# Attention weights as the larger of two products of per-node exponentials, with three buffers of masked products

## What was changed

exp(leaky_relu(f1 + f2)) is the larger of exp(f1 + f2) and exp(0.2 f1 + 0.2 f2), which is exp(0.2 f2) times the larger of exp(f1) exp(0.8 f2) and exp(0.2 f1). The exponentials of f1 are made once per core as rows, those of f2 once per node as columns; VectorE's one instruction per chunk now multiplies where it added, and its result is the weight. The factor exp(0.2 f2) of a node is put on its projected row (`whe`, 129 wide, with the column of ones that sums the weights) by ScalarE. The masked products have three buffers, the scaled rows beyond the own tiles three. The weight has two buffers, written by VectorE and read by GpSimd. For the last chunk the maxima and minima of `far_parts` come behind the masked product.

```diff
-            def exponentials(c, last):
-                if c >= 2:
-                    act.wait_ge(prob_ready, c - 1)
-                for i, cols in enumerate(pieces(c, last)):
-                    act.wait_ge(score_ready, c + 1 + i)
-                    nc.scalar.activation(weight[:, c % 2, cols], score[:, c % 2, cols], ACT.Exp,
-                                         bias=f2a[:, c:c + 1]).then_inc(exp_ready, 1)
+            def scale_rows(c):
+
+                act.wait_ge(wh_copied, c + 1)
+                if c >= OT + WHES:
+                    act.wait_ge(prob_used, c - OT - WHES + 1)
+                nc.scalar.activation(whe[:, row_slot(c)], whs[:, c], ACT.Copy, scale=e2a[:, c:c + 1]).then_inc(row_scaled, 1)
...
-                nc.scalar.activation(f2a[:, c:c + 1], f2_ps, ACT.Copy, scale=ALPHA)
-                nc.scalar.activation(f2_more[:, c:c + 1], f2_ps, ACT.Copy, scale=1 - ALPHA).then_inc(f2_ready, 1)
+                nc.scalar.activation(e2_more[:, c:c + 1], f2_ps, ACT.Exp, scale=1 - ALPHA).then_inc(e2_ready, 1)
+                nc.scalar.activation(e2a[:, c:c + 1], f2_ps, ACT.Exp, scale=ALPHA)
...
-                    nc.scalar.activation(f1_rows[:], f1_rows_ps, ACT.Copy)
-                    nc.scalar.activation(f1a_rows[:], f1_rows_ps, ACT.Copy, scale=ALPHA).then_inc(f1_rows_ready, 1)
+                    nc.scalar.activation(e1_rows[:], f1_rows_ps, ACT.Exp)
+                    nc.scalar.activation(e1a_rows[:], f1_rows_ps, ACT.Exp, scale=ALPHA).then_inc(e1_rows_ready, 1)
...
             def masked(c, last):
-                pool.wait_ge(exp_ready, c + 1)
+                pool.wait_ge(weight_ready, c + 1)
                 pool.wait_ge(mask_ready, c + 1)
                 if c < OT:
                     pool.wait_ge(own_summed, OT)
-                elif c >= OT + 2:
-                    pool.wait_ge(prob_used, c - OT - 1)
+                elif c >= OT + PROBS:
+                    pool.wait_ge(prob_used, c - OT - PROBS + 1)
...
             def attend(c, first, last):
                 pe.wait_ge(prob_ready, c + 1)
+                pe.wait_ge(row_scaled, c + 1)
...
-                    mm = nc.tensor.matmul(att_ps(t), prob_of(c)[:, t * P:(t + 1) * P], whs[:, c, :],
+                    mm = nc.tensor.matmul(att_ps(t), prob_of(c)[:, t * P:(t + 1) * P], whe[:, row_slot(c), :],
...
             def scores(c, last):
-                dve.wait_ge(f2_ready, c + 1)
-                dve.wait_ge(f1_rows_ready, 1)
+                dve.wait_ge(e2_ready, c + 1)
+                dve.wait_ge(e1_rows_ready, 1)
                 if c >= 2:
-                    dve.wait_ge(exp_ready, c - 1)
+                    dve.wait_ge(prob_ready, c - 1)
                 for cols in pieces(c, last):
-                    nc.vector.scalar_tensor_tensor(score[:, c % 2, cols], f1_rows[:, cols], f2_more[:, c:c + 1],
-                                                   f1a_rows[:, cols], ALU.add, ALU.max).then_inc(score_ready, 1)
+                    nc.vector.scalar_tensor_tensor(weight[:, c % 2, cols], e1_rows[:, cols], e2_more[:, c:c + 1],
+                                                   e1a_rows[:, cols], ALU.mult, ALU.max).then_inc(weight_ready, 1)
                 if c == last:
-                    far_parts(last)
-                    dve.wait_ge(exp_ready, c + 2)
+                    dve.wait_ge(weight_ready, c + 2)
...
                     nc.vector.tensor_tensor(prob_of(c)[:, cols], weight[:, c % 2, cols], mask[:, c, cols],
                                             ALU.mult).then_inc(prob_end_ready, 1)
+                    far_parts(last)
```

More of the change, by code:

```diff
@@ L81 @@
 CAUGHT_UP = 6
+PROBS = 3
+WHES = 3
 OWN_FRONT, OWN_FRONTS = 10, 1
@@ L146, in build @@
         offset = sb("offset", [P, OT], F32)
[L147 to L151, removed]
+        e_rows = sb("e_rows", [P, 2, OWN], F32)
+        e1_rows, e1a_rows = e_rows[:, 0], e_rows[:, 1]
+        e2_more = sb("e2_more", [P, NT], F32)
+        e2a = sb("e2a", [P, NT], F32)
+        whe = sb("whe", [P, OT + WHES, HW], F32)
+        weights = sb("weights", [P, 2 + PROBS, OWN], F32)
+        weight, prob = weights[:, 0:2], weights[:, 2:2 + PROBS]
         f_ends = sb("f_ends", [P, 4], F32)
@@ L192, in build @@
         number = a01t.rearrange("p s w -> p (s w)").bitcast(F16)[:, 0:P * NK].rearrange("p (m t) -> p m t", t=NK)
-        early = weights.rearrange("p k s i -> p (k s i)").bitcast(F16)
+        early = weights.rearrange("p k i -> p (k i)").bitcast(F16)
         at_row = early[:, 0:P * NK].rearrange("p (m t) -> p m t", t=NK)
-        at_chunk = early[:, P * NK:(P + NK) * NK].rearrange("p (k t) -> p k t", t=NK)
-        node_at = early[:, (P + NK) * NK:(P + 2 * NK) * NK].rearrange("p (k t) -> p k t", t=NK)
+        early_chunk = e_rows.rearrange("p k i -> p (k i)").bitcast(F16)
+        at_chunk = early_chunk[:, 0:NK * NK].rearrange("p (k t) -> p k t", t=NK)
+        node_at = early_chunk[:, NK * NK:2 * NK * NK].rearrange("p (k t) -> p k t", t=NK)
         early_index = sb("early_index", [P, EARLY], U32)
@@ L261, in build @@
         x1_turned, x1t_copied, wh_made, wh_copied = sem("x1_turned"), sem("x1t_copied"), sem("wh_made"), sem("wh_copied")
-        f1_diag_ready, f1_rows_made, f1_rows_ready = sem("f1_diag_ready"), sem("f1_rows_made"), sem("f1_rows_ready")
-        score_ready, exp_ready, prob_ready, prob_used, att_done = (
-            sem("score_ready"), sem("exp_ready"), sem("prob_ready"), sem("prob_used"), sem("att_done"))
+        f1_diag_ready, f1_rows_made, e1_rows_ready = sem("f1_diag_ready"), sem("f1_rows_made"), sem("e1_rows_ready")
+        weight_ready, prob_ready, prob_used, att_done = (
+            sem("weight_ready"), sem("prob_ready"), sem("prob_used"), sem("att_done"))
         ends_ready, far_ready, far_turned, top_ready, wide_known = (
@@ L272, in build @@
             sem("wide_done"))
-        wide_begun, off_ready = sem("wide_begun"), sem("off_ready")
-        f2_ready, prob_end_ready, centred, normed_end = (
-            sem("f2_ready"), sem("prob_end_ready"), sem("centred"), sem("normed_end"))
+        wide_begun, off_ready, f2a_ready, row_scaled = sem("wide_begun"), sem("off_ready"), sem("f2a_ready"), sem("row_scaled")
+        e2_ready, prob_end_ready, centred, normed_end = (
+            sem("e2_ready"), sem("prob_end_ready"), sem("centred"), sem("normed_end"))
         rden_ready, h_ready, h_exp_ready, h_step = sem("rden_ready"), sem("h_ready"), sem("h_exp_ready"), sem("h_step")
@@ L328, in pieces, with row_slot @@
             return [slice(0, OWN // 2), slice(OWN // 2, OWN)] if c == last else [slice(0, OWN)]
+        def row_slot(c):
+            return c if c < OT else OT + (c - OT) % WHES
         def prob_of(c):
-            return own_prob[:, c] if c < OT else prob[:, c % 2]
+            return own_prob[:, c] if c < OT else prob[:, c % PROBS]
         @block.sync
@@ L553, in round_of @@
                     act.wait_ge(f1_rows_made, 1)
-                    nc.scalar.activation(f1_rows[:], f1_rows_ps, ACT.Copy)
-                    nc.scalar.activation(f1a_rows[:], f1_rows_ps, ACT.Copy, scale=ALPHA).then_inc(f1_rows_ready, 1)
+                    nc.scalar.activation(e1_rows[:], f1_rows_ps, ACT.Exp)
+                    nc.scalar.activation(e1a_rows[:], f1_rows_ps, ACT.Exp, scale=ALPHA).then_inc(e1_rows_ready, 1)
                 if r != count + 1:
                     for c in there(scores_of(r), count):
-                        exponentials(c, OT + count - 1)
+                        scale_rows(c)
                 summed_now = there(sums_of(r), count)
@@ L604, in _ @@
                 act.wait_ge(rows_made, 1)
+                nc.scalar.activation(f2a[:], f2[:], ACT.Copy, scale=ALPHA).then_inc(f2a_ready, 1)
+                act.wait_ge(f2a_ready, 1)
                 nc.scalar.activation(a_row, ps[:, 4, :], ACT.Copy)
@@ L694, in chain_turn @@
                 if c == OT:
-                    pe.wait_ge(f1_rows_ready, 1)
+                    pe.wait_ge(e1_rows_ready, 1)
                 nc.tensor.transpose(x1_t_ps, x1_own[:, c] if c < OT else x1[:, c % 2], ident[:]).then_inc(x1_turned, 1)
@@ L1032, in scores @@
                         dve.wait_ge(own_summed, OT)
-                    elif c >= OT + 2:
-                        dve.wait_ge(prob_used, c - OT - 1)
+                    elif c >= OT + PROBS:
+                        dve.wait_ge(prob_used, c - OT - PROBS + 1)
                     nc.vector.tensor_tensor(prob_of(c)[:, cols], weight[:, c % 2, cols], mask[:, c, cols],
                                             ALU.mult).then_inc(prob_end_ready, 1)
+                    far_parts(last)
             def round_of(r, count):
```

## The computation

```python
def _L0_gnn_ref(x, adj, W, b):            # mean over neighbours, then a linear layer
    a = (adj == 1).astype(x.dtype)
    agg = jnp.einsum('ij,jf->if', a, x) / jnp.sum(a, axis=1, keepdims=True)
    return agg @ W.T + b

def _L1_gnn_ref(h, adj, W, a):            # graph attention
    Wh = h @ W
    f1, f2 = Wh @ a[:128, 0], Wh @ a[128:, 0]
    e = jax.nn.leaky_relu(f1[:, None] + f2[None, :], negative_slope=0.2)
    e = jnp.where(adj > 0, e, -9000000000000000.0)
    return jax.nn.elu(jax.nn.softmax(e, axis=1) @ Wh)

x = _layernorm(x + _L0_gnn_ref(x, adj, W0, b0))
x = _layernorm(x + _L1_gnn_ref(x, adj, W1, a))    # x: 4096 x 128, adj: 4096 x 4096, sparse
```

## Where the time went without the edit

| what | us |
|---|---|
| median of 3 runs | 170.62 (169.58 to 171.29) |
| span of the profiled execution, slowest core | 169.6 |
| spans of the eight cores | 160.7 to 169.6 |

### One profiled run, no edit

The page is one execution under the profiler, slowest core; times in us unless marked ns, Lnnn a source line. Parts: engine busy times, 40 slices in busy tenths (PEclk is TensorE's granted clock), DMA queues, the critical chain, the costliest instruction groups (busy, mean ns, idle before and its releaser), DMA issues.

```text
span 169.6 us, 2821 instructions; the slowest of 8 cores (160.7 to 169.6 us)
## 1 busy us (share of the span) xinstructions
PE 119.0 (70%) x903; PEld 101.1 (60%) x903; DVE 123.4 (73%) x279; ACT 63.9 (38%) x189; POOL 92.0 (54%) x132
## 2 busy tenths in 40 slices
PE   0391189968944977696689768749999999598000
PEld 0380189857833756474578546648999989486000
DVE  5324599799988967789659999992779784425760
ACT  2100299954000215254454706161534355343210
POOL 3000200008507796988978999999598685361020
PEclk9999557999995599999789996987999999999955
DMA  5899999993999999999999999999998000000011
GB/s 127 183 303 342 327 319 330 253 309 117 276 287 314 320 324 323 342 319 322 329 353 310 332 333 330 346 323 333 336 340 353 41 2 6 17 0 10 8 39 35
DMA packets 6370, 40.75 MB, mean 240 GB/s; under 512 B 832, under 2 KB 1600, under 8 KB 2240
## 3 DMA queue, kind: packets, MB, share of 16 engines
q0 software_dynamic: 3456, 29.10, 51.8%
q1 hardware_dynamic: 2016, 10.68, 20.8%
q10 hardware_dynamic: 864, 0.59, 1.2%
HBM read 40.11 MB, written 0.26 MB: 238 GB/s over the span
## 4 chain that ended last, share of the span: by engine, by line
DMA 32%; PE 30%; DVE 18%; issue 9%; POOL 6%; SPq 1%; ACT 1%; DVEq 0%; POOLq 0%
DMA early_rec<-rec_rest,index 15%; PE ps L729 11%; DMA arena<-rec_rest,index 9%; PE ps L747 8%; DMA arena<-xt 8%; PE ps L630 4%; DVE weights L925 3%; DVE own L872 3%; PE ps L641 2%; PE ps L715 2%; POOL weights L418 2%; POOL early_rec L391 2%; DVE reach L879 1%; PE ps L702 1%; DVE y L973 1%
## 5 line engine op out<-in xcount | busy, mean ns | idle before, releaser
L729 PE MATMUL ps<-xparts,a01t 128*128 128x257 f16 x384 | 53.4, 291 | 3.4 <-DVE a01t L1001 2.5
L729 PEld LDWEIGHTS ps<-xparts,a01t 128*128 128x128 fp8e5 x384 | 39.8, 105 | 11.4 <-issue 3.5
L1024 DVE SCALAR_TENSOR_TENSOR weights<-f_rows,f_more,f1a_rows 128x512 f32<-128x512 f32 (+1 forms) x17 | 12.5, 760 | 10.4 <-ACT f_more L525 7.5
L538 ACT ACTIVATE a01t<-ps 128x1024 int16<-128x1024 int16 x12 | 12.2, 1015 | 19.8 <-PE ps L715 19.8
L715 PE MATMUL ps<-ident,a 128*128 128x128 f32 x96 | 14.7, 288 | 7.1 <-DVE a L994 4.5
L630 PE MATMUL ps<-w0t_sb,arena 128*128 128x128 f32 x64 | 12.5, 380 | 9.9 <-DMA arena<-xt 7.0
L630 PEld LDWEIGHTS ps<-w0t_sb,arena 128*128 128x128 f32 x64 | 11.9, 289 | 10.4 <-issue 9.9
L715 PEld LDWEIGHTS ps<-ident,a 128*128 128x128 f32 x96 | 11.4, 147 | 8.7 <-DVE a L994 5.9
L747 PE MATMUL ps<-whs,weights 128*128 128x129 f32 x96 | 13.7, 293 | 3.7 <-POOL weights L418 3.7
L641 PE MATMUL ps<-xparts,own 128*128 128x257 f16 x128 | 15.1, 274 | 1.6 <-DVE own L872 1.6
L418 POOL TENSOR_TENSOR weights<-weights,mask 128x512 f32<-128x512 f32 (+1 forms) x12 | 14.0, 1174 | 3.4 <-ACT weights L546 3.4
(11 more groups left out here) (135 smaller groups left out, 228.1 us busy)
## 6 DMA issues: line engine op xcount, KB each, us to landing
arena<-own_t SPq DMA_DIRECT2D x8, 1024.0 KB, 17.1
arena<-xt SPq DMA_DIRECT2D x4, 512.0 KB, 10.6
x_own_sb<-x_own ACTq DMA_DIRECT2D x1, 256.0 KB, 13.8
out<-arena SPq DMA_DIRECT2D x1, 128.0 KB, 1.9
out<-arena ACTq DMA_DIRECT2D x1, 128.0 KB, 2.3
arena<-rec_first,index POOLq DMA_INDIRECT x6, 21.6
arena<-rec_rest,index POOLq DMA_INDIRECT x6, 22.9
w0t_sb<-w0t SPq DMA_DIRECT2D x1, 64.0 KB, 2.3
```

Of the source, the lines that this page charges most:

```text
L538: nc.scalar.activation(a01t[:, k % 2, N // 8:N // 4].bitcast(I16), ps[:, 3, :].bitcast(I16), ACT.Copy).then_inc(copied_last, 1)
L729: mm = nc.tensor.matmul(ps[:, 4 + k % 2, 0:XW], a01t_tiles[:, k % 2, q, :, b], xparts[:, q * NB + b, :], start=(q == 0 and b == 0), stop=( ...
L1024: nc.vector.scalar_tensor_tensor(score[:, c % 2, cols], f1_rows[:, cols], f2_more[:, c:c + 1], f1a_rows[:, cols], ALU.add, ALU.max).then_i ...
```

## On the chip

Slower: a run takes 2.3% more time than it did.

The changed kernel takes 174.72 us (173.80 to 176.37) where the one before takes 170.93 us (169.58 to 171.29, the earlier runs and one more): 1.0234 of it, 95% interval 1.0175 to 1.0292. The profiled execution has a span of 174.6 us on its slowest core (core 6); the eight cores lie between 165.9 and 174.6 us.

What follows compares the result with a forecast made beforehand. The prediction took TensorE, not the exponential, to bound most of the span from 113.5 to 145.7 us. From 170.6 us, plus 0.5 for the VectorE-GpSimd tie, minus 0.3 in the tail, it forecast 170.8 us, range 168.6 to 173.0.

Steps and rivals of the forecast that it cites:

- TensorE is busy 32.1 of 32.2 us from 113.5 on: From 113.5 to 145.7 us TensorE is full and its matmuls unchanged, so removing ScalarE's 512-wide exponentials gains nothing.
- The change ties VectorE closer to GpSimd: Before 113.5 us: scores wait for masked products two chunks back; the copy is delayed, TensorE starting about 106.3 instead of 102.38.
- Most of the 4 us are absorbed: TensorE's later start mostly vanishes in its 2.41 us idle before 111.53; net cost 0 to 1.5 us, likeliest 0.5.
- The opposite case: TensorE's later start at 106.3 is not absorbed, 3 of 4 us reach the end: 173.5 us; slower by over 1%: 0.28.
- Tail: At the end, halved exponentials (0.91 us) disappear, but VectorE's instructions only change order: gain 0 to 0.8 us, likeliest 0.3.
- The sum: Whole kernel: 170.6 us, plus 0.5 net cost of the tie, minus 0.3 gained in the tail, gives 170.8 us.

## Afterwards

### Why the prediction was wrong

**The main cause.** Nearly all of the slowdown of 2.3% (170.93 to 174.72 us) comes from one wait. With the exponential gone from between them, VectorE writes the weights and GpSimd reads them from the same two buffers, so VectorE may score a chunk only when GpSimd has masked the one two back. Adding this wait alone to the kernel before made that one take 1.0246 of its time; four buffers instead of two in the changed kernel brought it to 1.0048, and placing the scores behind the copy and the sums, with two buffers, to 1.0057. Four buffers with the maxima in the tail back ahead of the last masked product brought it to 0.9999.

**TensorE is busy 32.1 of 32.2 us from 113.5 on, so the exponentials give nothing there: right.** With the loop taken out and the exponentials still removed the kernel is at 0.9999 to 1.0057 of before, depending on the variant, although ScalarE has 5.3 us less to do. With four buffers and the old order in the tail, the stretch from the score of chunk 10 to that of chunk 13 took 20.05 us, against 20.12 before. But TensorE's full stretch was no shelter: the loop runs on in it to 130.7 us, and TensorE is busy only 28.09 of its 32.20 us in the changed kernel.

**The change ties VectorE closer to GpSimd; the scores wait for the masked products and the copy starts 4 us later: right, in mechanism.** In the profile after, VectorE waits five times for masked products, 9.4 us in all, and TensorE 7.3 us for the copy (3.9 us at the longest).

**Most of the 4 us are absorbed, because TensorE stood idle 2.41 us before 111.53 and GpSimd's chain does not need the delayed copy; net cost 0 to 1.5 us: this step failed.** GpSimd's norm chain does not need the copy, but it needs the moments (mean and variance of each row), and the sums that make them stand behind the copy in VectorE's program. Before, GpSimd had slack there in the rounds that the prediction looked at: VectorE's moments were done at 96.52, and GpSimd, busy until then with its gather and the addition behind it, took them up only at 100.39. After, it takes them up 0.1 us after they are made, in every turn of the loop. First before, then after:

```profile
96.34 0.18 DVE L979 BATCH_NORM_AGGREGATE moments<-stats 128x2 f32<-128x6 f32 x1
100.39 0.63 POOL L399 TENSOR_TENSOR vare<-moments,eps_col 128x1 f32<-128x1 f32 x1
```

```profile
100.39 0.18 DVE L989 BATCH_NORM_AGGREGATE moments<-stats 128x2 f32<-128x6 f32 x1
100.65 1.19 POOL L407 TENSOR_TENSOR vare<-moments,eps_col 128x1 f32<-128x1 f32 x1 [0.16 <-DVE moments L989]
```

So the delay is no shift of one round, which a later idle time could swallow, but a loop through two in-order engines. It turns at 8.86 us a round where rounds took 7.27 before, and by chunk 10 the scores are 6.0 us later, measured from chunk 0. I followed the delay through one pass (score, copy, aggregation) and asked who else was idle then; I should have asked whether anything behind the delayed instruction feeds the engine that was waited for. The opposite case, that 3 us of the 4 reach the end and the time is 173.5 us, had the right direction and nearly the size, but as a delay that is paid once.

That an engine's instructions stand in line is seen from the copy itself: in the next turn of the loop the transposes that it copies were over by 113.04, yet it starts only at 116.12, when the second of the two stalled weights is all but done (the row of both ends at 116.20).

```profile
112.01 1.03 PE L724 MATMUL ps<-ident,a 128*128 128x128 f32 x8
114.07 2.13 DVE L1034 SCALAR_TENSOR_TENSOR weights<-e_rows,e_more 128x512 f32<-128x512 f32 x2 [1.88 <-POOL weights L426]
116.12 0.68 DVE L1011 TENSOR_SCALAR a01t<-ps 128x512 int32<-128x512 int32 x1
```

The Trainium skill says the same in "PSUM — Partial Sum Buffer", Engine vs sequencer instructions: the queues of ScalarE, VectorE and GpSimd "are strict FIFO". The trace agrees.

**Tail: gain 0.3 us; VectorE has the same instructions there, only in another order: wrong in sign, small.** It lost 0.47 us (5.32 instead of 4.85 from the last score to the first reciprocal). The traces split it: with four buffers of weights the stretch took 5.34 us, and 4.42 us when the maxima stood ahead of the last product again, as before the change. So the other order cost 0.9 us, and the rest of the change gained 0.43 us. VectorE's last product now began beside GpSimd's and took 0.75 us instead of 0.42, and the pause between VectorE's last instruction and that reciprocal was 2.8 to 3.1 us behind the small maxima instead of 2.3 to 2.6 us behind the product. The same instructions in another order are not the same time. Why the pause itself is half a us longer there stays open.

**The sum.** 170.6 + 0.5 - 0.3 = 170.8 us should have been about + 4.5 in the loop, net of what comes back after it, and + 0.5 in the tail. The sizes of both terms come from the traces after, 6.0 - 1.5 and 5.32 - 4.85; execution to execution the start of chunk 0 varies by over 1 us (it came 1.3 us earlier in the profile after), so their 5.0 us meet the measured 3.8 us only roughly.

**What did not explain the loop's length.** GpSimd's small steps take 1.19 and 1.52 us in the loop because they end with VectorE's 2048-wide instruction. With VectorE made to begin that instruction only behind GpSimd's chain, the chain fell from 3.3 to 1.2 us, but the masked products then met the binarisation, 3.13 us for two instead of 2.15, and the kernel rose to 1.0413 of before. The sharing moves and does not go away, so how long the loop would be without any of it was not measured. GpSimd's own load does not explain it either: in the last turn of the loop GpSimd has no gather to issue and stands idle for 2.68 us before its chain, and the turn takes 9.00 us all the same.

### What to carry to other kernels

When a stage between two engines is removed, its buffers go too: count how far the producer could run ahead before (here two scores and two exponentials) and after (two weights), and add the buffers back. For an in-order engine ask what stands behind the new wait in its program, and follow that until it comes back to the engine waited for or reaches none: a loop is paid in every round, a shift once. Where buffers are short, moving the instruction that may wait behind those that others need did as well here (1.0057 against 1.0048 of before).

### What the runs showed of the hardware

VectorE and GpSimd hold each other up in whole instructions. In the changed kernel a GpSimd step on one element a partition that began at 100.65 beside a 2048-wide VectorE instruction (100.57 to 101.80) ended at 101.84. The next one, begun at 101.82 beside VectorE's mask (101.71 to 102.19), ended at 103.36, just after VectorE's following instruction (102.10 to 103.32) had ended too; where VectorE does not run beside them the two steps take 0.19 and 0.22 us. With VectorE made to begin its 2048-wide instruction behind the chain, GpSimd's 512-wide product had begun first (100.47 against 100.55), and it was VectorE's instruction that grew, from 1.23 to 2.09 us. The Trainium skill, "SBUF — State Buffer", SBUF: two separate sides, describes such a lock: of a GpSimd instruction and a VectorE instruction that runs in a 2-port mode (or has two inputs in SBUF, where GpSimd's reads SBUF), the one that starts first keeps the shared pair of ports for the whole instruction, and the other blocks. The trace agrees in that whole instructions are held up and in that the instruction that began 0.08 us earlier was the one not held up (100.57 against 100.65, and 100.47 against 100.55); which mode VectorE's instructions ran in, no row shows.

```profile
100.57 1.23 DVE L998 TENSOR_SCALAR a<-early_rec 128x2048 fp8e5<-128x2048 int32 x1
100.65 1.19 POOL L407 TENSOR_TENSOR vare<-moments,eps_col 128x1 f32<-128x1 f32 x1 [0.16 <-DVE moments L989]
...
101.71 0.48 DVE L1001 TENSOR_SCALAR mask<-early_rec,valid 128x512 fp8e5<-128x512 int32 x1
101.82 1.54 POOL L409 TENSOR_SCALAR neg_mean<-moments 128x1 f32<-128x1 f32 x1
102.10 1.22 DVE L1004 TENSOR_SCALAR a<-early_rec 128x2048 fp8e5<-128x2048 int32 x1
```

In the loop the two engines fall into step, so that this meeting, which before came in some rounds only, comes in every one.
